# First loads of a gated FFN spread differently over two DMA queues, with a shorter TensorE warm-up

### Which function is being tuned?

```python
# x (16, 256, 256), cond (16, 64), norm_w (256, 64), up_w (2048, 256), down_w (256, 1024), all f32
scale = cond @ norm_w.T + 1.0
ms = jnp.mean(x * x, axis=-1, keepdims=True)
h = x * (scale[:, None, :] * jax.lax.rsqrt(ms + EPS))
u = h @ up_w.T
val, gate = jnp.split(u, 2, axis=-1)
h = val * jax.nn.gelu(gate, approximate=False)
y = act_quant(h) @ weight_quant(down_w).T      # rows to 8 bit, weights to -1, 0, 1
return y + x
```

### What was edited?

The first load of cond (the columns of cond and of norm_w's k = 0, 64 rows) is cut into two of 32 rows, one at the head of SyncE's queue and one at the head of ScalarE's. The x columns of row 0, which stood at the head of ScalarE's queue, come second on SyncE's. The up weights of k = 1 move from the end of ScalarE's queue to SyncE's, ahead of the x columns of k = 1. The warm-up has 4 long fillers and no short one ahead of the scale product, where it had 5 and 1, and 1 short one behind it, where it had 2.

```diff
--- before.py
+++ after.py
@@ -32,7 +32,7 @@
 
 FP16_BIAS = 1536.0
 ROUND_FP16 = ROUND + 0x6600
-WARM_LONG, WARM_SHORT, WARM_LAST = 5, 1, 2
+WARM_LONG, WARM_LAST = 4, 1
 RSQRT_SEED = float(0x5F3759DF)
 RSQRT_STEPS = 3
 
@@ -66,6 +66,7 @@
         up_sb = sb("up_sb", [P, UP_BLOCKS, K, BLOCK], F32)
         down_sb = sb("down_sb", [P, FCH, D], F32)
         cond_norm_sb = sb("cond_norm_sb", [C, batches + D], F32)
+        COND_ROWS = [slice(0, C // 2), slice(C // 2, C)]
         COND_FIRST = [slice(0, batches + P), slice(batches + P, batches + D)]
         norm_sb = cond_norm_sb[:, batches:batches + D].rearrange("c (k p) -> c k p", k=K)
 
@@ -136,7 +137,8 @@
                    3: xt_sb[:, :, :, :].rearrange("p o k t -> p (o k t)")[:, (bodies - 2) * K * body_tokens:]}
 
 
-        cond_loaded = [sem(f"cond_loaded{k}") for k in range(K)]
+        cond_loaded = sem("cond_loaded")
+        cond_rows_loaded = [sem(f"cond_rows_loaded{n}") for n in range(len(COND_ROWS))]
         up_first_loaded = [sem(f"up_first_loaded{n}") for n in range(len(FIRST_PIECES))]
         up_loaded = [sem(f"up_loaded{n}") for n in range(1, UP_BLOCKS)]
         down_loaded = sem("down_loaded")
@@ -330,9 +332,12 @@
                     gather_blocks(i, 3, True)
 
 
-            sp.dma_start(cond_norm_sb[:, COND_FIRST[0]], cond_norm_t[:, COND_FIRST[0]]).then_inc(cond_loaded[0], 16)
-            sp.dma_start(cond_norm_sb[:, COND_FIRST[1]], cond_norm_t[:, COND_FIRST[1]]).then_inc(cond_loaded[1], 16)
+            sp.dma_start(cond_norm_sb[COND_ROWS[0], COND_FIRST[0]], cond_norm_t[COND_ROWS[0], COND_FIRST[0]])\
+                .then_inc(cond_rows_loaded[0], 16)
+            sp.dma_start(xt_sb[:, 0, 0, 0:TOK], x_cols[0, :, 0, 0:TOK]).then_inc(xt_first_loaded[0], 16)
+            sp.dma_start(cond_norm_sb[:, COND_FIRST[1]], cond_norm_t[:, COND_FIRST[1]]).then_inc(cond_loaded, 16)
             sp.dma_start(xt_sb[:, 0, 0, TOK:body_tokens], x_cols[0, :, 0, TOK:body_tokens]).then_inc(xt_first_loaded[1], 16)
+            sp.dma_start(up_sb[:, 0, 1, :], up_t[:, 0, 1, :]).then_inc(up_first_loaded[EXTRA + 1], 16)
             sp.dma_start(xt_sb[:, 0, 1, :], x_cols[0, :, 1, :]).then_inc(xt_loaded, 16)
             sp.dma_start(up_sb[:, 1, :, :], up_t[:, 1, :, :]).then_inc(up_loaded[0], 16)
             sp.dma_start(x_sb[:, 0:ROWS, :, :], x_rows[0:ROWS].rearrange("b p j d -> p b j d")).then_inc(x_loaded, 16)
@@ -419,7 +424,11 @@
 
             def scale_product(k):
 
-                pe.wait_ge(cond_loaded[k], 16)
+                if k == 0:
+                    for rows_loaded in cond_rows_loaded:
+                        pe.wait_ge(rows_loaded, 16)
+                else:
+                    pe.wait_ge(cond_loaded, 16)
                 nc.tensor.matmul(scale_ps[k][:, 0:P], norm_sb[:, k, :], cond_norm_sb[:, 0:P],
                                  start=False, stop=True).then_inc(scale_ps_ready, 1)
 
@@ -564,7 +573,6 @@
                 nc.tensor.matmul(scale_ps[k][:, 0:P], unit[:, :], unit[:, :], start=True, stop=False)
             pe.wait_ge(warm_ready, 1)
             warm_up(WARM_LONG, BLOCK)
-            warm_up(WARM_SHORT, P)
             scale_product(0)
             warm_up(1, BLOCK)
             warm_up(WARM_LAST, P)
@@ -699,8 +707,9 @@
                     if j == 2 and not last:
                         next_squares(i)
 
-            act.dma_start(xt_sb[:, 0, 0, 0:TOK], x_cols[0, :, 0, 0:TOK]).then_inc(xt_first_loaded[0], 16)
-            for n, (k, columns) in enumerate(FIRST_PIECES):
+            act.dma_start(cond_norm_sb[COND_ROWS[1], COND_FIRST[0]], cond_norm_t[COND_ROWS[1], COND_FIRST[0]])\
+                .then_inc(cond_rows_loaded[1], 16)
+            for n, (k, columns) in enumerate(FIRST_PIECES[:EXTRA + 1]):
                 act.dma_start(up_sb[:, 0, k, columns], up_t[:, 0, k, columns]).then_inc(up_first_loaded[n], 16)
             act.wait_ge(bias_ready, 1)
             nc.scalar.activation(gelu[:, 0, 0:1], round_bias[:, :], ACT.Gelu)
```

### What does the profiler show before the change?

The page is one execution under the profiler, slowest core; times in us unless marked ns, Lnnn a source line. Parts: engine busy times, 40 slices in busy tenths (PEclk is TensorE's granted clock), DMA queues, the critical chain, the costliest instruction groups (busy, mean ns, idle before and its releaser), DMA issues.

```text
span 213.6 us, 4160 instructions
## 1 busy us (share of the span) xinstructions
PE 209.8 (98%) x1069; PEld 172.0 (81%) x1069; DVE 178.4 (83%) x392; ACT 143.4 (67%) x204; POOL 24.4 (11%) x122
## 2 busy tenths in 40 slices
PE   8999999999999999999999999999999999999994
PEld 3888888788888888888888788888888888878884
DVE  1699999999898939979598877979689795998884
ACT  4369899998657947369476694567753696745631
POOL 1000331002300140001300032000410004000000
PEclk9999999999999999999999999999999999999999
DMA  5992004965496542963449533785229654254565
GB/s 138 364 412 83 2 0 97 287 150 111 98 289 154 152 98 67 253 156 117 98 153 210 141 122 63 252 190 147 62 60 274 151 139 92 69 85 133 175 109 179
DMA packets 75069, 31.69 MB, mean 148 GB/s; under 512 B 64560, under 2 KB 65712, under 8 KB 74928
## 3 DMA queue, kind: packets, MB, share of 16 engines
q1 hardware_dynamic: 74480, 30.88, 54.0%
q10 hardware_dynamic: 576, 0.66, 1.1%
HBM read 19.47 MB, written 12.06 MB: 148 GB/s over the span
## 4 chain that ended last, share of the span: by engine, by line
PE 98%; DVE 0%; issue 0%; POOL 0%; POOLq 0%
PE gate_ps L486 34%; PE val_ps L486 34%; PE y_ps L513 8%; PE gate_ps L431 3%; PE y_ps L431 3%; PE val_ps L431 3%; PE setup_ps L513 2%; PE spare_ps L513 2%; PE setup_ps L486 2%; PE y_ps L418 1%; PE setup_ps L431 1%; PE spare_ps L486 1%; PE spare_ps L431 1%; PE val_ps L599 0%; PE val_ps L584 0%; PE spare_ps L423 0%
## 5 line engine op out<-in xcount | busy, mean ns | idle before, releaser
L617 ACT ACTIVATE gelu<-gate_ps,rs 128x512 f32<-128x512 f32 x58 | 38.8, 676 | 33.4 <-PE gate_ps L486 29.8
L819 DVE TENSOR_TENSOR h<-val_ps,gelu 128x512 f32<-128x512 f32 x57 | 38.8, 680 | 18.1 <-PE val_ps L486 13.3
L626 ACT ACTIVATE h_round<-h,round_bias,quant 128x1024 f32<-128x1024 f32 x28 | 34.9, 1245 | 20.1 <-DVE quant L872 20.0
L486 PE MATMUL val_ps<-up_hi,xs_hi 128*128 128x512 f32 (+1 forms) x108 | 42.7, 395 | 0.0
L486 PE MATMUL gate_ps<-up_hi,xs_hi 128*128 128x512 f32 x108 | 42.0, 389 | 0.0
L486 PE MATMUL gate_ps<-up_hi,xs_lo 128*128 128x512 f32 x108 | 42.0, 389 | 0.0
L486 PE MATMUL gate_ps<-up_lo,xs_hi 128*128 128x512 f32 x108 | 42.0, 389 | 0.0
L486 PE MATMUL val_ps<-up_hi,xs_lo 128*128 128x512 f32 (+1 forms) x108 | 41.9, 388 | 0.0
L486 PE MATMUL val_ps<-up_lo,xs_hi 128*128 128x512 f32 (+1 forms) x108 | 41.9, 388 | 0.0
L636 ACT ACTIVATE h_int<-h_round 128x1024 bf16<-128x1024 f32 x30 | 41.0, 1366 | 0.9
L886 DVE STREAM_TRANSPOSE h_blocks<-h_int 128x512 int32<-128x512 int32 x30 | 33.4, 1112 | 1.3 <-ACT h_int L636 0.9
(11 more groups left out here) (148 smaller groups left out, 251.5 us busy)
## 6 DMA issues: line engine op xcount, KB each, us to landing
block_rows<-h_blocks SPq DMA_DIRECT2D x30, 256.0 KB, 2.2
h_q<-block_rows SPq DMA_DIRECT2D x120, 64.0 KB, 2.6
x_sb<-x_rows SPq DMA_DIRECT2D x8, 512.0 KB, 3.6
xt_sb<-x_cols SPq DMA_DIRECT2D x7, 512.0 KB, 4.6
y_rows<-x_sb SPq DMA_DIRECT2D x14, 256.0 KB, 2.4
up_sb<-up_t SPq DMA_DIRECT2D x3, 512.0 KB, 8.2
down_sb<-down_t SPq DMA_DIRECT2D x1, 1024.0 KB, 11.1
y_rows<-x_sb SPq DMA_DIRECT2D x4, 128.0 KB, 1.8
```

The costliest lines, as they stand in the source:

```text
L486: mm = nc.tensor.matmul(out[:, 0:columns.stop - columns.start], x_part, up_part[:, n, k, columns], start=(m == 0), stop=(m == len(every) - 1))
L617: nc.scalar.activation(gelu[:, gelu_slot(i, j, c), :], pair(i, j, c)[0][:, :], ACT.Gelu, scale=rs[:, j:j + 1]).then_inc(gelu_ready, 1)
L626: nc.scalar.activation(h_round[:, slot, :], h_of(i, j)[:, 0:FF], ACT.Identity, scale=quant[:, j:j + 1], bias=bias[:, :])\
L819: nc.vector.tensor_tensor(rows[:, columns], pair(i, j, c)[1][:, :], gelu[:, gelu_slot(i, j, c), :], ALU.mult)\
```

### How long did it take before?

| what | us |
|---|---|
| median of 3 runs (lowest, highest) | 215.47 (215.09, 215.56) |
| the profiled execution's own time | 215.43 |
| its span in the profile | 213.6 |
| TensorE (PE) busy | 209.8 (98%) |
| its weight loads (PEld) busy | 172.0 (81%) |
| VectorE (DVE) busy | 178.4 (83%) |
| ScalarE (ACT) busy | 143.4 (67%) |
| GpSimd (POOL) busy | 24.4 (11%) |

### Faster or slower?

The edit cost 0.55% of the run time.

The changed kernel takes 216.41 us (median of 6 runs, 216.0 to 217.28); the kernel before 215.04 us (6 runs). The ratio is 1.0055, with a 95% interval of 1.004 to 1.0071: slower by about 1.4 us, and on the other side from the forecast. The profiled execution is the slowest of the six (217.28 us, span 215.5 against 213.6), so its gaps are larger than those of the median.

What follows compares the result with a forecast made beforehand. TensorE, busy for 98% of the span, was taken to bound the kernel, so only an earlier first real product would gain. The sum was 215.47 - 0.23, about 215.2 us; range 214.7 to 215.8.

Steps and rivals of the forecast that it cites:

- cond lands about 0.3 us sooner: Head loads: cond, landing 2.7 us after issue, should land near 3.3 us with half the rows per queue, setting the scale product's start.
- The first real product starts 0.45 us earlier, near 4.85 us: TensorE's first gate_ps product, at 5.28 us before, should start 0.45 us sooner; row 0's x columns land near 3.9 us.
- The higher pace comes at the same moment as before, about 6.7 us: TensorE's early products: with the pace step unmoved, 0.45 us holds two slow products, saving 2 x 0.114 = 0.23 us later.
- The k = 1 data have slack: Second part of the head: VectorE waited until 8.20 us for x columns, but TensorE took them only near 9.5 us.
- The way to the other side: Less filler, a gap before the scale product: higher pace up to 2 us later, at half cost, 216.3 us; slower: 0.18.

### Why was the prediction wrong?

The kernel was forecast at 215.2 us, a little faster than the 215.47 known then; it takes 216.41 us against 215.04, 0.55% slower.

**The main cause.** The exchange at the heads of the two load queues made the loads behind them land later, and that alone is enough for the whole loss: with cond halved over both heads and row 0's x columns second on SyncE's queue, but the old warm-up and the old place of the k = 1 weights, the kernel took 216.54 us against 215.19 (ratio 1.0071). In its profiled execution the x columns of k = 1 reached VectorE at 9.73 us instead of 8.20, and the val products started at 13.54 us instead of 12.30, which is the loss; TensorE's pace also stepped up late there (9.2 us), so how much of it a late pace alone would have cost isn't separated. Moving the k = 1 weights alone gave 215.49 us. In all six profiled kernels with cond halved, 0.32 to 0.36 MB had moved by 4 us, against 0.49 to 0.52 MB in the five with cond whole at one head. In the changed kernel the first weights landed at 4.72 us instead of about 3.8, and ScalarE began on them at 4.74 us instead of 4.14, where it had been busy with other work until then.

**The second cause, which overlaps the first.** The shorter warm-up alone, on the old loads, took 216.06 us against 215.16 (ratio 1.0051). It doesn't add to the first: the changed loads with the old warm-up took 216.41 us, just what the changed kernel takes. TensorE reaches the second part of the head late either because its pace steps up late or because the k = 1 data come late, and the later of the two counts.

Point by point:

- *cond lands about 0.3 us sooner.* Right in direction, too small in size: a half took 1.8 to 1.9 us from issue instead of 2.7, so cond was there at about 2.65 us. The forecast had cond's landing set the start of the scale product. In fact TensorE was still busy with its four long fillers when cond landed, and their end set the start, at 3.19 us instead of 3.73.
- *The first real product starts 0.45 us earlier, near 4.85 us.* This step failed. (Its own terms, 0.5 us of filler less ahead and 0.1 behind, give 4.68 us; the filler did end at 4.63.) It started at 5.30 us against 5.28. The forecast took the old landing times of what stands behind cond as if they would hold, put row 0's x columns at 3.9 us and left the first weights out. The columns landed near 4.5 us (issue at 1.21, 3.3 us to landing), VectorE began on them at 4.66 us, and the weights landed at 4.72 us. The 0.5 us that cond gained came out as 0.67 us of idle TensorE.
- *The higher pace comes at the same moment as before, about 6.7 us.* This step failed too, and made the largest difference in the profiled execution: it came at about 11.2 us. The 12 first products took 2.90 us instead of 2.30 (+0.60), the second scale product 0.72 instead of 0.42 (+0.30), the six products behind it 11.61 - 8.92 = 2.69 instead of 9.58 - 7.99 = 1.59 (+1.10); with 0.02 us at the start and 0.03 behind, that is the 2.06 us by which the val products start later. The late k = 1 columns alone would have let the val products start near 9.26 + 3.8 = 13.1 us, so the last 1.3 us are the pace's. That a hole in the filler can do this without any late load is shown by the kernel before with nothing but the three fillers behind the scale product removed: idle for 0.45 us at that place, it took 216.72 us against 215.16.
- *The k = 1 data have slack.* Only 0.3 us. In the changed kernel with 8 short fillers behind the scale product instead of 1, which close the hole, the pace stepped up near 5.2 us, but the k = 1 x columns came 0.7 us later than before the change (8.93 against 8.20 us), TensorE waited for them, and the kernel took 216.25 us. The slack of 12.30 - 8.20 - 3.8 = 0.3 us was smaller than the delay.
- *The way to the other side.* The forecast named a gap before the scale product and a later step, at 216.3 us (its terms, 2 us at half cost on top of 215.24, give 216.2), which is close to the measured time by luck. The gap opened behind the scale product instead, the step came 4.5 us later and not 2, and the late loads would have cost as much without it. Its chance of 0.18 was too low: the sum had no term for what a load at both heads does to the loads behind.

The Trainium skill (TensorE: Matmul & The Clock Gate, Part 1: The HAM clock gate) says that a gate sets the array's clock by how busy the engine has been of late, and that the point of change varies from run to run. The traces agree in the main, with one profiled execution of each kernel: the four without an idle stretch ahead of the first real products stepped up by 6.7 us at the latest, the five with one of 0.3 us or more at 7.9 to 14 us. Two with only 0.05 and 0.12 us of it stepped late as well, at 9.2 and 9.3 us. The first of these two, with cond halved, row 0's x columns second on SyncE's queue and the old warm-up, had kept TensorE busy for 3.60 us between 1.4 and 5.0 us; so had the same kernel with the k = 1 weights moved too, and it stepped up at 5.1 us. So the moment can differ by microseconds with the same work ahead of 5 us, and that a hole costs time rests on the median times, not on where the step lies in a single trace. The runs of the kernel with the shorter warm-up alone spread over 2.2 us, those of the kernel before over 1.1.

Two things stay open. Each half of the exchange costs more alone than both together: cond halved alone took 218.34 us, row 0's columns moved alone 218.37, both 216.54. For the columns the trace shows why (they land at 6.3 us, while the weights at the head of the other queue land early enough for ScalarE at 3.53 us, and TensorE is idle for 1.52 us); for cond the only profiled execution is 216.62 us, well under its median, and doesn't show it. And how the median loss with changed loads and old warm-up (1.25 us) divides between late data and a late pace isn't settled: its profiled execution, the fastest, shows 0.35 us of late data, and with the k = 1 columns moved to ScalarE's queue the runs spread from 214.8 to 217.8 us.

### What carries over to other kernels?

When a small load is made to land sooner by giving it a place on a second queue, list everything that stood behind it on both and ask which of it ends the next wait: here the scale came 0.5 us sooner, but ScalarE began on the first weights 0.6 us later, so no product started earlier. Filler ahead of the first product is sized to the last of the operands that it waits for, not to the first, and it is worth more than its own time, since a hole of half a microsecond there cost 1.5 us; filling it brought little here (216.25 us against 216.41), as the loads were late too. In a head where two limits lie 0.3 us apart, undoing one part of a change can show no gain and prove nothing about it.

### What did the runs show that was not expected?

- Three fillers taken out just ahead of TensorE's real work cost 1.5 us. By the traces a short idle stretch there goes with a later step of its pace: without one it came at 4.8 to 6.7 us, with 0.45 us at 7.9 us, with 0.67 us at 11.2 us, with 1.52 us at about 14 us, but also with 0.05 us at 9.2 us, so that its length alone doesn't tell (one profiled execution each, and the step moves between executions too).
- Two loads of 18 KB at the heads of two queues left little flowing behind them: from 2.2 to 2.8 us the changed kernel moved 0.06 MB where the kernel before moved 0.09 and the kernel with row 0's columns moved alone, whose first head is the weights, 0.19 MB. Weights issued at 1.20 us had hardly begun to flow at 2.8 us (DMA view of the changed kernel, 2.2 to 2.8 us):

```profile
DMA packets 66, 0.06 MB, mean 106 GB/s; under 512 B 3, under 2 KB 66, under 8 KB 66
...
q1 hardware_dynamic: 56, 0.06, 29.1%
q10 hardware_dynamic: 10, 0.01, 6.9%
```

By queue stand packets, MB and the share of 16 engines. The second queue (q10) is ScalarE's: 10 packets in that stretch, against 85 in the kernel before. With cond alone halved, and row 0's x columns second on ScalarE's queue, it was the other queue that hardly flowed in the same stretch, with 0.08 MB in all:

```profile
q10 hardware_dynamic: 80, 0.07, 39.9%
q1 hardware_dynamic: 7, 0.00, 1.8%
```

So a short load ahead doesn't by itself hold its own queue up; what decides which of the two flows wasn't tried.
